# Writing out the chunks of a test-time learner, with the first h of a chunk from old weights and Silu on ScalarE

**Trace summary.** One profiled execution on the slowest core, in us unless ns is written; L12 is line 12 of the kernel. 1 busy time (PEld: TensorE's weight loads), 2 busy tenths in 40 slices (PEclk: granted clock), 3 DMA queues, 4 the chain that ended last, 5 costly groups with the idle time before them and its releaser, 6 DMA issues. The chain is left out here.

```text
span 1831.8 us, 24744 instructions
## 1 busy us (share of the span) xinstructions
PE 1390.6 (76%) x8546; PEld 781.4 (43%) x8546; DVE 1139.8 (62%) x2952; ACT 569.6 (31%) x975; POOL 408.9 (22%) x424
## 2 busy tenths in 40 slices
PE   5874577699999998799969964278845588778657
PEld 3652233233333222366643333135533377667525
DVE  6995576478889993145542238677746466666544
ACT  2111224366676778322212311001101322222122
POOL 4763312311010010000001112233311132332311
PEclk9885666689999999899989976688875787787769
DMA  3000000000000000100000000000000000000000
GB/s 134 1 1 23 12 13 1 1 1 2 2 2 2 2 2 2 69 1 1 0 1 1 1 0 0 1 0 1 0 1 0 1 0 0 0 0 0 0 1 23
DMA packets 6712, 13.72 MB, mean 7 GB/s; under 512 B 417, under 2 KB 4706, under 8 KB 6242
## 3 DMA queue, kind: packets, MB, share of 16 engines
q1 hardware_dynamic: 6626, 12.60, 1.9%
HBM read 11.36 MB, written 1.05 MB: 7 GB/s over the span
## 5 line engine op out<-in xcount | busy, mean ns | idle before, releaser
L1100 DVE TENSOR_REDUCE l1b_max_parts<-l1b_ring 128x1 f32<-128x512 f32 (+3 forms) x640 | 349.6, 604 | 62.3 <-PE l1b_ring L958 34.7
L1058 ACT ACTIVATE l1b_probs<-l1b_stP 128x1024 f32<-128x1024 f32 (+3 forms) x320 | 269.6, 894 | 114.9 <-PE l1b_stP L971 71.2
L954 PE MATMUL l1b_ring<-l_kT,l_qT 64*128 64x512 bf16 (+3 forms) x640 | 197.4, 391 | 29.3 <-DVE l1b_max_parts L1100 18.8
L971 PE MATMUL l1b_stP<-l_qT,l_kT 64*128 64x512 bf16 (+3 forms) x640 | 148.4, 388 | 13.5 <-DMA l_qT<-l1b_neg_max_rows 10.3
L988 PE MATMUL l1b_oP<-l1b_probs,l_v_ones 128*9 128x512 f32 (+3 forms) x1280 | 154.8, 558 | 0.0
L954 PEld LDWEIGHTS l1b_ring<-l_kT,l_qT 64*128 64x128 bf16 x640 | 52.4, 96 | 199.5 <-DVE l1b_max_parts L1100 163.2
L1183 POOL TENSOR_TENSOR l1b_reciprocal<-l1b_o_tokens,l1b_minus_one 128x16 f32<-128x16 f32 x16 | 46.9, 2931 | 285.6 <-ACT l1b_o_tokens L1067 285.6
L503 POOL TENSOR_TENSOR l_prod<-l_pr,l_kv 128x2048 f32<-128x2048 f32 x16 | 87.4, 5469 | 26.6 <-ACT l_pr L453 26.6
L1434 DVE TENSOR_TENSOR l1d_act<-l1d_silu,l1d_vP 128x512 f32<-128x512 f32 x64 | 43.7, 687 | 76.7 <-ACT l1d_silu L1364 75.3
L161 PE MATMUL l_front_bank<-weights,l_front_out 128*128 128x128 f32 x80 | 17.1, 352 | 81.8 <-DVEq L183 81.8
L390 PE MATMUL l_scP<-l_prod,weights 128*128 128x256 f32 x256 | 72.3, 446 | 6.6 <-DVE l_prod L524 6.6
(11 more groups left out here) (412 smaller groups left out, 2860.7 us busy)
## 6 DMA issues: line engine op xcount, KB each, us to landing
weights<-in_w_dram SPq DMA_DIRECT2D x1, 2759.0 KB, 12.4
l1b_angles<-in_angles_dram SPq DMA_DIRECT2D x4, 512.0 KB, 4.4
l_expert_weights<-in_experts_w_dram SPq DMA_DIRECT2D x1, 2048.0 KB, 8.5
l_qT<-l1b_neg_max_rows SPq DMA_DIRECT2D x64, 3.0 KB
l_expert_weights<-in_experts_w_dram SPq DMA_DIRECT2D x1, 1024.0 KB, 10.5
out_dram<-x SPq DMA_DIRECT2D x1, 1024.0 KB, 4.5
weights<-in_w_dram SPq DMA_DIRECT2D x1, 963.0 KB, 14.1
x<-in_x_dram SPq DMA_DIRECT2D x1, 768.0 KB, 5.9
```

The lines of the kernel that those rows point to most:

```text
L954: last = pe.matmul(scP[:, 0:w], M.QT[half, g, h // 2, t * P:(t + 1) * P], M.KT[half, g, h // 2, c * BL:c * BL + w], start=True, stop=c < qc)
L971: last = pe.matmul(stP[p][:, h, r * P:BL], M.KT[half, g, p, kt * P:(kt + 1) * P], M.QT[half, g, p, qc * BL + r * P:(qc + 1) * BL], start=T ...
L1058: act.activation(PT[:, e % PROBS, 2 * p:2 * p + 2, r * P:BL], stP[p][:, :, r * P:BL], ACT.Exp, scale=float(1.0 / np.sqrt(np.float32(D)))). ...
L1100: dve.tensor_reduce(mx[:, c, t % TB, h:h + 1], source(it)[:, 0:score_width(t, c)], AX.X, ALU.max).then_inc(s_free["D"], 1)
```

**Timings so far.**

- time, median of 3 runs: 1835.48 us (1835.43 to 1835.59)
- the profiled execution, its own time: 1833.62 us
- its span: 1831.8 us
- TensorE, matmuls busy: 1390.6 us, 76%
- VectorE busy: 1139.8 us, 62%
- ScalarE busy: 569.6 us, 31%
- GpSimd busy: 408.9 us, 22%
- learning stage, 1460 to 1732 us: TensorE / VectorE / ScalarE / GpSimd busy: 221.67 / 164.71 / 57.39 / 82.19 us of 272
- granted TensorE clock in that stage, share of full speed: 0.80
- the same in 1400 to 1460 us: 0.73

**Computes.**

```python
def _mlp(params, h):
    W1, b1, W2, b2 = params
    return jax.nn.silu(h @ W1 + b1) @ W2 + b2
kv = x @ W_KV
k, v = jnp.split(kv, 2, axis=-1)
...
def loss_fn(params, k_t, v_t):
    return jnp.mean((_mlp(params, k_t) - v_t) ** 2)
def step(params, kvt):
    k_t, v_t = kvt
    g = jax.grad(loss_fn)(params, k_t, v_t)
    return (tuple((p - LR * gp for p, gp in zip(params, g))), None)
params, _ = jax.lax.scan(step, (W1, b1, W2, b2), (k, v))
return _mlp(params, x @ W_Q)
```

**Patch.** In `keys_and_values` the loop over blocks is written out, and each chunk's keys are also multiplied with those of the chunk before it; the products, plus one and scaled by -LR / 4, are stored in MX. In `learn` the quick pass gets bodies of its own, written out for 16 chunks and 4 rounds with constants in their waits; the loops stay for the full pass. The first h of chunk c is the product of its keys with the W1 that lacks the last update, issued in the last round of chunk c - 1, plus the product of the last G with MX; the updates of W1, b1, W2, b2 are done during the next chunk's first round, that of W2T by accumulating on TensorE and a copy on ScalarE. The activation aT is one Silu on ScalarE in place of a tanh there and a product on VectorE; the factor two goes into the constants. The matmuls of a round stand in another order, VectorE forms M2 and M3 behind G, and GpSimd's sums each wait for a G of the next chunk's rounds and read buffers that alternate between chunks.

```diff
         M.M1 = S.sb("M1_all", [P, T])
+        M.MX = S.sb("MX_all", [P, T])
...
                     pe.wait_ge(s_k, i + 1)
+                    if i > 0:
+                        pe.wait_ge(s_m1, i)
                     for j in range(TB):
                         kj = k4[:, j * P:(j + 1) * P]
                         last = pe.matmul(gramP[:, j, :], kj, kj, start=True, stop=True)
                     last.then_inc(s_gram, 1)
+                    if i > 0:
+                        pe.wait_ge(s_kT, i)
+                        pe.wait_ge(s_mx, i)
+                    for j in range(0 if i else 1, TB):
+                        former = k4[:, (j - 1) * P:j * P] if j else M.kT[:, i * BL - P:i * BL]
+                        last = pe.matmul(crossP[:, j, :], former, k4[:, j * P:(j + 1) * P], start=True, stop=True)
+                    last.then_inc(s_cross, 1)
+                    if i > 0:
+                        pe.wait_ge(s_key, i)
                     for j in range(TB):
                         last = pe.transpose(keyP[:, j * P:(j + 1) * P], k4[:, j * P:(j + 1) * P], M.eye)
                     last.then_inc(s_keyP, 1)
-                    if more:
-                        pe.wait_ge(s_key, i + 1)
-                        pe.wait_ge(s_m1, i + 1)
-
-                blocks(pe, body)
 
...
+                    if i + 1 < NB:
                         front.stats(dve, M, own, i + 1)
                         front.apply(dve, M, own, i + 1, after=i + 1)
-                        assert own.n == PER, own.n
                     dve.wait_ge(s_gram, i + 1)
-                    M1 = M.M1[:, i * BL:(i + 1) * BL] if isinstance(i, int) else M.M1[:, bass.ds(i * BL, BL)]
-                    dve.scalar_tensor_tensor(M1.rearrange("p (t q) -> p t q", t=TB), gramP[:, :, :], 1.0,
+                    dve.scalar_tensor_tensor(M.M1[:, at(i)].rearrange("p (t q) -> p t q", t=TB), gramP[:, :, :], 1.0,
                                              M.before4[:, :].rearrange("p (a q) -> p a q", a=1).broadcast_to([P, TB, P]),
                                              ALU.add, ALU.mult).then_inc(s_m1, 1)
-
-                blocks(dve, body)
+                    dve.wait_ge(s_cross, i + 1)
+                    x = 0 if i else 1
+                    dve.tensor_scalar(M.MX[:, i * BL + x * P:(i + 1) * BL].rearrange("p (t q) -> p t q", q=P), crossP[:, x:TB, :],
+                                      1.0, -LR / 4, ALU.add, ALU.mult).then_inc(s_mx, 1)
...
+        other = [S.sb(n, [P, 2, P]) for n in ("odd_ae", "odd_ae_before", "odd_ae_last")]
...
+        R = QUICK
+        tile = lambda x, c: x[:, c * P:(c + 1) * P]
+        ae_of = lambda c, r: (other if c % 2 else ae)[max(0, r - (R - 3))]
+        AL = A2[:, (R - 1) % 2, :]
+
+        def quick_tensor(pe):
+            def start(c):
+                if c >= 2:
+                    pe.wait_ge(q_w1, c - 1)
+                ins = pe.matmul(b_(hTP), M.W1[:, :], tile(M.kT, c), start=True, stop=c == 0)
+                if c == 0:
+                    ins.then_inc(q_h0, 1)
+
+            def last_updates(c):
+                pe.wait_ge(q_E, R * c)
+                pe.matmul(b_(aaP), AL, E[:, :], start=True, stop=True)
+                pe.matmul(aaP[:, P:P + 1], E[:, :], allones[:, 0:1], start=True, stop=True).then_inc(q_dw2, 1)
+
+            def first_updates(c):
+                pe.matmul(b_(dP), tile(M.Kt, c - 1), G4[:, :], start=True, stop=True)
+                pe.matmul(dP[:, P:P + 1], G4[:, :], allones[:, 0:1], start=True, stop=True).then_inc(q_d1, 1)
+
+            def first_round(c):
+                aT, eT = ae_of(c, 0)[:, 0, :], ae_of(c, 0)[:, 1, :]
+                n = R * c
+                if c > 0:
+                    pe.wait_ge(q_G, n)
+                    pe.matmul(b_(hTP), G4[:, :], tile(M.MX, c), start=False, stop=True).then_inc(q_h0, 1)
+                    last_updates(c)
+                pe.wait_ge(q_hb, c + 1)
+                pe.transpose(b_(hP), hb[:, :], M.eye).then_inc(q_hP, 1)
+                if c > 0:
+                    pe.wait_ge(q_E2, c)
+                    pe.matmul(b_(eeP), E2[:, :], AL, start=False, stop=True).then_inc(q_dw2t, 1)
+                    pe.wait_ge(q_w2h, c)
+                pe.wait_ge(q_aT, n + 1)
+                pe.matmul(b_(oP), M.W2h[:, :], aT, start=True, stop=True).then_inc(q_o, 1)
+                if c > 0:
+                    pe.wait_ge(q_b2, c)
+                pe.matmul(b_(aaP), aT, aT, start=True, stop=True).then_inc(q_aa, 1)
+                if c > 0:
+                    first_updates(c)
+                pe.matmul(b_(hTP), M.eye, hb[:, :], start=True, stop=False)
+                if c > 0:
+                    pe.wait_ge(q_w2t, c)
+                pe.wait_ge(q_e, n + 1)
+                pe.matmul(b_(gP), eT, M.W2T[:, :], start=True, stop=True).then_inc(q_g, 1)
+                pe.transpose(b_(etP), eT, M.eye).then_inc(q_et, 1)
+                pe.matmul(b_(eeP), eT, eT, start=True, stop=True).then_inc(q_ee, 1)
+                pe.wait_ge(q_A, n + 1)
+                pe.matmul(b_(hP), hb[:, :], M.eye, start=True, stop=False)
+
+            def round(c, r):
+                aT, eT = ae_of(c, r)[:, 0, :], ae_of(c, r)[:, 1, :]
+                n, k = R * c + r, (R - 1) * c + r
+                pe.wait_ge(q_G, n)
+                pe.matmul(b_(hTP), G4[:, :], tile(M.M1, c), start=False, stop=True).then_inc(q_hT, 1)
+                pe.matmul(b_(hP), tile(M.M1, c), G4[:, :], start=False, stop=True).then_inc(q_hP, 1)
+                pe.wait_ge(q_E, n)
+                pe.wait_ge(q_M2, k)
+                pe.matmul(b_(oP), E[:, :], M2[:, :], start=True, stop=False)
+                pe.wait_ge(q_aT, n + 1)
+                pe.matmul(b_(oP), M.W2h[:, :], aT, start=False, stop=True).then_inc(q_o, 1)
+                pe.wait_ge(q_M3, k)
+                pe.matmul(b_(gP), M3[:, :], A2[:, 1 - r % 2, :], start=True, stop=False)
+                if r < R - 1:
+                    pe.matmul(b_(aaP), aT, aT, start=True, stop=True).then_inc(q_aa, 1)
+                    pe.matmul(b_(hTP), M.eye, hb[:, :], start=True, stop=False)
+                elif c + 1 < NCH:
+                    start(c + 1)
+                pe.wait_ge(q_e, n + 1)
+                pe.matmul(b_(gP), eT, M.W2T[:, :], start=False, stop=True).then_inc(q_g, 1)
+                pe.transpose(b_(etP), eT, M.eye).then_inc(q_et, 1)
+                if r < R - 1:
+                    pe.matmul(b_(eeP), eT, eT, start=True, stop=True).then_inc(q_ee, 1)
+                    pe.wait_ge(q_A, n + 1)
+                    pe.matmul(b_(hP), hb[:, :], M.eye, start=True, stop=False)
+                elif c + 1 < NCH:
+                    pe.matmul(b_(eeP), M.eye, M.W2T[:, :], start=True, stop=False)
+
+            pe.wait_ge(s_set, 1)
+            start(0)
+            for c in range(NCH):
+                first_round(c)
+                for r in range(1, R):
+                    round(c, r)
+            pe.wait_ge(q_G, R * NCH)
+            first_updates(NCH)
+            last_updates(NCH)
+
+        def quick_scalar(act):
+            act.wait_ge(s_set, 1)
+            for c in range(NCH):
+                for r in range(R):
+                    n = R * c + r
+                    if r == 0:
+                        act.wait_ge(q_hb, c + 1)
+                        if c >= 2:
+                            act.wait_ge(q_diff, c - 1)
+                    else:
+                        act.wait_ge(q_hT, (R - 1) * c + r)
+                    act.activation(ae_of(c, r)[:, 0, :], b_(hTP) if r else hb[:, :], ACT.Silu).then_inc(q_aT, 1)
+                    act.wait_ge(q_hP, n + 1)
+                    act.activation(tt[:, :], b_(hP), ACT.Tanh, scale=0.5).then_inc(q_tt, 1)
+                    if r == 0 and c > 0:
+                        act.wait_ge(q_dw2t, c)
+                        act.copy(M.W2T[:, :], b_(eeP)).then_inc(q_w2t, 1)
+                    act.wait_ge(q_et, n + 1)
+                    act.copy(E[:, :], b_(etP)).then_inc(q_E, 1)
+                    if r == R - 1 and c + 1 < NCH:
+                        act.activation(E2[:, :], b_(etP), ACT.Copy, scale=-LR / 2).then_inc(q_E2, 1)
+
+        def quick_vector(dve):
+            def w1_update(c):
+                dve.wait_ge(q_d1, c)
+                dve.scalar_tensor_tensor(M.W1[:, :], b_(dP), -LR / 4, M.W1[:, :], ALU.mult, ALU.add)
+                dve.scalar_tensor_tensor(M.b1[:, :], dP[:, P:P + 1], -LR / 4, M.b1[:, :], ALU.mult, ALU.add).then_inc(q_w1, 1)
+
+            def w2_update(c):
+                dve.wait_ge(q_dw2, c)
+                dve.scalar_tensor_tensor(M.W2h[:, :], b_(aaP), -LR / 4, M.W2h[:, :], ALU.mult, ALU.add).then_inc(q_w2h, 1)
+                dve.scalar_tensor_tensor(M.b2[:, :], aaP[:, P:P + 1], -LR, M.b2[:, :], ALU.mult, ALU.add).then_inc(q_b2, 1)
+
+            for c in range(NCH):
+                dve.wait_ge(q_h0, c + 1)
+                if c > 1:
+                    dve.wait_ge(q_w1, c - 1)
```

(136 more changed lines are left out.)

**Predicted.** One dependent chain across the engines, none saturated, was taken to bound the learning stage. From 17.06 to 11.4 us a chunk, 16 x 5.6 = 90 us less, keys stage 6 us more: 1752 us, range 1736 to 1780.

**Outcome.** Run time went down by 4.4%.

The changed kernel took 1754.68 us, median of 4 runs (1751.82 to 1757.18), against 1835.53 us (1835.43 to 1835.65) for the kernel before, run beside it: a ratio of 0.9559, 95% interval 0.9542 to 0.9576, or 80.9 us less. The profiled execution took 1757.18 us, its span is 1755.4 us.

A forecast was written before the change was run, and what follows sets the result against it.

The forecast's parts named there:

- the slow second round: Learning stage, second round of a chunk: expected to go, since TensorE no longer idles between chunks and its full clock holds.
- The ways to a slower kernel: Learning stage: Silu's rounding fails the settle test, full pass of 386 rounds a chunk, over 16,000 us more; slower 0.04.
- The sum of 90 us for the stage: Learning stage: 3.3 + 3 x 2.6 = 11.1, with slack 11.4 us a chunk; 16 x 5.6 = 90 us less.

**Why the prediction was right.**

1752 us was forecast (1736 to 1780), 1754.68 measured. The main cause is a shorter dependent chain in each of the 16 learning chunks, together with a TensorE that no longer falls to its lower clock: a chunk takes 11.51 us instead of 17.00, which makes 86.1 us of the learning stage (82.4 up to the last chunk's start, 3.7 in the last). The parts, each measured by undoing it alone in the changed kernel, or by doing it alone in the kernel before:

| part | us a chunk | us of the whole time |
|---|---|---|
| clock, gap filled in the kernel before | 1.72 | 28.6 |
| Silu in one step | 1.47 | 23.5 |
| first h from old weights and the cross product | 1.20 | 17.7 |
| loops over chunks written out, in the kernel before | 0.70 | 13.5 |
| order of matmuls | 0.64 | 9.9 |
| GpSimd's sums held back | 0.54 | 6.7 |

The column of chunks comes from one profile of each kernel. In the column of times, the last two rows were taken in a session in which the kernel before took 1833.86 us, 1.7 less than beside the changed kernel; by their ratios to it they are 11.3 and 7.6 us.

The parts add up to 6.27 us a chunk where 5.49 were gained, so they overlap. Writing the loops out also shortened TensorE's gap, from 1.55 to 0.85 us, and gave part of the clock back, 0.80 to 0.83: that is 0.2 us of its 0.70. Some 0.14 us of the 1.20 is again the clock, in two chunks. Where the remaining 0.4 us overlap was not tried.

- Removing the VectorE product between tanh and the matmul was put at 0.31 us a round. Put back alone in the changed kernel, it cost 0.32 us in the later rounds and 0.52 in the first. Right; after the clock it is the largest part. The step rested on Tanh and Silu sharing a table set, and no table load stands at either in the changed kernel. The Trainium skill (ScalarE: Activation LUTs, Table sets: the hidden batching unit) says that functions come in named sets and that only a switch of set costs a load; the traces of both kernels, with four loads in all and none in this stage, agree.
- The reordered matmuls were to bring a later round to 2.6 us. Measured 2.67 to 2.69, but the reason given was wrong in part. The forecast read the last round, 0.62 us shorter than the mean of the two before it, as what matmuls in the queue ahead of g cost. Those two rounds took 3.92 and 3.16 us, and with the gap filled, at full clock, both took 3.16: 0.38 of the 0.62 us was the low clock and 0.24 was left for the queue. The new order also takes only one of the four matmuls from ahead of g; with the old order these rounds take 2.91 us, so it gives 0.22. The 2.6 us came out near because 3.16 less 0.31 for the product and 0.22 for one matmul is 2.63; that is luck as far as the queue goes.
- From last G to next start h 0.87 us was forecast and 0.87 measured; from there to the first G 2.4 and 2.53 (it was 4.25, of which 1.06 went with the gap filled alone). But the forecast put the whole fall from 2.81 us down to the updates and the product with the new W1. Only 1.15 of the 1.94 us in the chunks shown came back when these were put on the path again (0.87 to 2.02). Another 0.5 came with writing the loops out, which the forecast did not name: with that alone, this way fell from 2.81 to 2.31 us and the kernel took 13.5 us less. The 0.29 us left may be VectorE's update of W2T, of 0.28 us, which moved to TensorE and ScalarE; it was not tried alone.
- TensorE's clock was expected to stay full once its gap between chunks was gone. It did, 0.99 against 0.80, and the unchanged chain with the gap filled by idle matmuls took 28.6 us less. That shows the gap as the cause. The prediction had no separate term for it; it was in the 7.06 us from the last G to the first G of the next chunk and in the slow second round.
- My later expectation that the updates put back on the path would lower the clock again, for 45 to 55 us, fell: 17.7 us, clock 0.97. With idle time of 0.55 us at every start h the clock fell in two of the fifteen chunks behind the first one; with the 1.55 us of the kernel before, and 0.62 us behind it, it fell in every chunk.
- Holding GpSimd's sums back had no term in the sum; with all of them started at once behind a chunk's last e, as before, the kernel took 6.7 us more, net of the 2.3 us by which the last chunk's sums now end later.
- The keys stage was to cost 6 us more and cost 4.6.
- The ways to a slower kernel did not occur: the second pass of 386 rounds a chunk was not run.

The sum of 90 us for the stage was near the 86.1 measured because the period was taken from start h to start h, which holds every cost on the way, named or not. The new chunk was built up from its own pieces, 0.87, 2.4 and three times 2.6, and not by taking priced savings from the old one, so costs that the forecast had not named, such as the 0.5 us of the loops, went with it.

**What to carry to other kernels.**

In a loop whose steps depend on each other, read one whole period from event to event, and count what the next period will need; the engine shares don't tell it. Before shortening such a chain, look for TensorE's gap in it and the granted clock behind the gap: filling the gap with matmuls that nothing reads gave 28.6 us, a third of this gain, in four lines. Where a side task on GpSimd may run at any time, let it wait until VectorE is on PSUM operands or idle.

**What the runs showed of the hardware.**

- A 1.55 us pause of TensorE, with a second one of 0.62 us behind the next transpose, was followed by a round and a half, 1546.4 to 1551.4 us in the chunk whose h starts at 1544.68, in which a 128x128 float32 matmul pair passed every 0.42 us instead of every 0.22, the lower of the two levels (1.2 and 2.4 GHz). With matmuls that nothing reads in both pauses, which left 0.44 and 0.48 us, the granted clock of the stage was 0.99.
- The length of a pause does not settle it alone. With the updates put back ahead of the first h, every chunk has the same pause of 0.55 us; the clock stayed full in most and fell to 0.87 over two. With the loops written out, nearly every chunk has pauses of 0.85 and about 0.8 us; four successive ones ran at 0.80, 0.89, 0.89 and 0.80, and the chunk times repeat in that pattern. What decides between these was not tried.
- VectorE operations on 128x128 tiles with two inputs, both in SBUF, take 0.28 to 0.29 us alone and 0.50 to 0.82 where a GpSimd operation ran beside them for most of their time (0.70 and 0.80 for z, 0.50 for w, 0.82 for the first activation before the change). The one that forms A, which reads PSUM, kept 0.28 us beside it. The Trainium skill (Advanced Engine Details and Errata, Miscellaneous Facts) states that GpSimd shares a read and a write interface with VectorE, and names instructions with two SBUF inputs among those in conflict; these rows agree.
- The loops over chunks on four engines cost 0.5 us a chunk on the path: with them written out, an idle time of 0.60 us on VectorE ahead of the start h was gone, which the profile had put down to a wait for VectorE's own last write.
